# Attention with both heads' values in column halves and the softmax sums in column quarters

### What does this kernel compute?

```python
def _L0_attn_ref(x, gamma, Wq, Wkv, W_bilinear, Wo):
    ...
    xn = (x - mu) / jnp.sqrt(var + LN_EPS) * gamma
    q = xn @ Wq
    k, v = jnp.split(xn @ Wkv, 2, axis=-1)           # 16 heads of 64
    ...                                              # rotary on q and k
    kt = jnp.einsum('bhnd,hde->bhne', k, W_bilinear)
    sim = jnp.einsum('bhid,bhjd->bhij', q, kt)
    attn = jax.nn.softmax(sim, axis=-1)
    out = jnp.einsum('bhij,bhjd->bhid', attn, v)
    return out.transpose(0, 2, 1, 3).reshape(b, n, INNER) @ Wo

x = x + _L0_attn_ref(_layernorm(x), ...)             # x: 4 x 4096 x 1024
x = x + _L0_ffn_ref(_layernorm(x), ...)              # top 2 of 8 experts, 1024 -> 2048 -> 1024
```

### What was edited?

The values of both heads become two 64-column matmuls that write the two halves of the partitions of one bank (pb[4]). The ones are no longer beside the values (VT falls from 384 to 256); the sums come from matmuls with 32 columns of ones, in four column quarters of the other bank (pb[5]): two heads, even and odd steps. They are done for four steps at once, in every fourth step. VectorE adds the two quarters of each head at the end of a chunk; for that it makes four copies of 32 partitions and one addition, where it had made four copies of 64 partitions. The projections k, q, v, o and l are written as two 64-column matmuls each. In pairs 0 to 6 the pieces are placed by an account of each step's work, and one more step of each 32 may take them (the fourth); the exponentials have 11 buffers, not 7. `late`, the step in which a product with the values is made, starts one step earlier.

```diff
-NP = 7
-VT = 384
+NP = 11
+VT = 256
...
         def values_of(g, i):
 
-            return a_v[g][:, 2 * i * VT:(2 * i + 2) * VT].rearrange(
-                "p (b k f) -> p b k f", k=3, f=64)[:, :, 0:3:2, :]
+            return a_v[g][:, 2 * i * VT:(2 * i + 2) * VT]
...
-        FILLED = [off for off in range(6, 128) if off % 32 not in (1, 2, 3)]
+        FILLED = [off for off in range(6, 128) if off % 32 not in (1, 2)]
+        WORK = {"b": 2.0, "n": 2.0, "t": 2.5, "z": 1.5, "w": 1.0, "r": 0.5, "s": 0.5}
...
-                r = e.matmul(bank, w[:, piece * 128:(piece + 1) * 128],
-                             a_xnT[:, piece, i * 512:(i + 1) * 512],
-                             start=(piece == 0), stop=(piece == 7))
+                for h in range(2):
+                    r = e.matmul(bank[h * 64:(h + 1) * 64, :],
+                                 w[:, piece * 128 + h * 64:piece * 128 + (h + 1) * 64],
+                                 a_xnT[:, piece, i * 512:(i + 1) * 512],
+                                 start=(piece == 0), stop=(piece == 7))
             elif kind == "v":
                 g = group_of(q)
                 tile = 2 * i + piece // 4
                 if piece == 0 and i in (0, 8):
                     e.wait_ge(S["wvs"], g + 1)
                 for d in (piece % 4 * 2, piece % 4 * 2 + 1):
-                    r = e.matmul(bank[:, (tile % 2) * 256:(tile % 2 + 1) * 256],
-                                 a_xnT[:, d, tile * 128:(tile + 1) * 128],
-                                 a_wv[:, d * 256:(d + 1) * 256],
-                                 start=(d == 0), stop=(d == 7))
+                    for h in range(2):
+                        tok = tile * 128 + h * 64
+                        r = e.matmul(bank[h * 64:(h + 1) * 64,
+                                          (tile % 2) * 256:(tile % 2 + 1) * 256],
+                                     a_xnT[:, d, tok:tok + 64],
+                                     a_wv[:, d * 256:(d + 1) * 256],
+                                     start=(d == 0), stop=(d == 7))
             elif kind == "b":
...
-                return e.matmul(bank, a_aoT[:, piece * OWN + m * 128:piece * OWN + (m + 1) * 128],
-                                r_wo[:, piece * D + oh * 512:piece * D + (oh + 1) * 512],
-                                start=(piece == 0), stop=(piece == 6))
+                for h in range(2):
+                    tok = piece * OWN + m * 128 + h * 64
+                    r = e.matmul(bank[h * 64:(h + 1) * 64, :], a_aoT[:, tok:tok + 64],
+                                 r_wo[:, piece * D + oh * 512:piece * D + (oh + 1) * 512],
+                                 start=(piece == 0), stop=(piece == 6))
+                return r
...
-            return 5 + j * 28 // 31
+            return 4 + j * 29 // 31
...
+            if js == 0 and n:
+                e.wait_ge(S["aev"], n // 32)
             for hp in range(2):
-                if js == 0 and n:
-                    e.wait_ge(S["aev"], 2 * (n // 32 - 1) + hp + 1)
-                v0 = js * VT + p % 2 * 192 + hp * 64
-                r = e.matmul(pb[4 + hp], a_v[p // 2 % 2][:, v0:v0 + 128],
+                v0 = js * VT + p % 2 * 128 + hp * 64
+                r = e.matmul(pb[4][hp * 64:(hp + 1) * 64, :], a_v[p // 2 % 2][:, v0:v0 + 64],
                              a_p[n % NP][:, hp * 512:(hp + 1) * 512],
                              start=(js == 0), stop=(js == 31))
             r.then_inc(S["av"], 1)
+
+        def sums_pe(e, n):
+
+            js = n % 32
+            if n == 3:
+                e.wait_ge(S["v0e"], 16)
+            if js == 3 and n > 3:
+                e.wait_ge(S["sev"], n // 32)
+            for k in range(n - 3, n + 1):
+                for hp in range(2):
+                    part = (2 * hp + k % 2) * 32
+                    r = e.matmul(pb[5][part:part + 32, :], c_ones128b[:, 0:32],
+                                 a_p[k % NP][:, hp * 512:(hp + 1) * 512],
+                                 start=(k % 32 < 2), stop=(k % 32 >= 30))
+            r.then_inc(S["ss"], 1)
...
+        def own_work(off):
+            ks = [k for k in values_at(128 + off)]
+            return 1.5 + len(ks) + 0.5 * (len(ks) > 0) + 2.0 * sum(k % 4 == 3 for k in ks)
+
+        def spread(q, level):
+
+            steps, room, fill = [[] for _ in range(128)], 0.0, list(pieces_of(q))
+            for off in FILLED:
+                room += min(max(0.0, level - own_work(off)), 2.2)
+                while fill and room > 0.0:
+                    steps[off].append(fill.pop(0))
+                    room -= WORK.get(steps[off][-1][0], 1.0)
+            return steps, fill
...
-                return [list(itertools.islice(fill, pieces_due(p + 1, off)))
-                        for off in range(128)], list(fill)
+
+                level = 3.0
+                while spread(p + 1, level)[1]:
+                    level += 0.02
+                return spread(p + 1, level)
...
+                    for k in values_at(n):
+                        if k % 4 == 3:
+                            sums_pe(e, k)
             for n in (1024, 1025):
                 for k in values_at(n):
                     values_pe(e, k)
+            sums_pe(e, 1023)
...
+                    e.wait_ge(S["ss"], (n - NP) // 4 + 1)
...
-                if c == 31:
-
-                    e.tensor_copy(a_rec[0:64, :], pb[4][64:128, :]).then_inc(S["aev"], 2)
-                    return
-                e.tensor_copy(a_rec[0:64, :], pb[4][64:128, :])
-                e.tensor_copy(a_av[0:64, :], pb[4][0:64, :]).then_inc(S["aev"], 1)
-                e.tensor_copy(a_rec[64:128, :], pb[5][0:64, :])
-                e.tensor_copy(a_av[64:128, :], pb[5][64:128, :]).then_inc(S["aev"], 1)
+                if c < 31:
+                    e.tensor_copy(a_av, pb[4]).then_inc(S["aev"], 1)
+                e.wait_ge(S["ss"], 8 * (c + 1))
+
+
+                e.tensor_copy(a_rec[0:32, :], pb[5][32:64, :])
+                r = e.tensor_copy(a_rec[32:64, :], pb[5][0:32, :])
+                if c < 31:
+                    e.tensor_copy(a_rec[64:96, :], pb[5][96:128, :])
+                    r = e.tensor_copy(a_rec[96:128, :], pb[5][64:96, :])
+                else:
+                    e.wait_ge(S["aex"], 2)
+                r.then_inc(S["sx"], 1)
+                e.wait_ge(S["sx"], c + 1)
+                e.tensor_tensor(out=a_rec, in0=a_rec, in1=pb[5], op=ALU.add).then_inc(S["sev"], 1)
                 return
             part = slice((k - 1) * 128, k * 128)
-            e.wait_ge(S["aev"], 2 * c + 2)
-            if c == 31:
-                e.wait_ge(S["aex"], 3 if k == 4 else 1)
+            e.wait_ge(S["sev"], c + 1)
+            if k == 4:
+                if c < 31:
+                    e.wait_ge(S["aev"], c + 1)
+                else:
+                    e.wait_ge(S["aex"], 3)
```

More of the change, by code:

```diff
@@ L176, in build_nc @@
         a_v[0] = A.bf16(32 * VT)
-        assert A.off == base + 135 * KB
+        assert A.off <= base + 135 * KB
+        A.off = base + 135 * KB
         a_xnT = A.bf16(8 * SEQ).rearrange("p (d t) -> p d t", t=SEQ)
@@ L223, in build_nc @@
         n_xn = [A.bf16(D) for _ in range(4)]
-        n_x = [A.f32(D)]
+        n_x = [A.f32(D) for _ in range(3)]
         assert A.off <= p_off + NP * 2048
@@ L228, in build_nc @@
         A.off = v1_off
-        n_x += [A.f32(D) for _ in range(6)]
+        n_x += [A.f32(D) for _ in range(4)]
         assert A.off <= v1_end
-        def ones_of(g):
-            return a_v[g].rearrange("p (b f) -> p b f", f=192)[:, :, 64:128]
         def values_of(g, i):
-            return a_v[g][:, 2 * i * VT:(2 * i + 2) * VT].rearrange(
-                "p (b k f) -> p b k f", k=3, f=64)[:, :, 0:3:2, :]
+            return a_v[g][:, 2 * i * VT:(2 * i + 2) * VT]
         BEHIND, LAST = 7, 40
@@ L479, in unit_dve @@
                     e.wait_ge(S["ap"], 32)
-                    e.memset(ones_of(1), 1.0)
-                e.tensor_copy(values_of(g % 2, i), bank.rearrange(
-                    "p (b k f) -> p b k f", k=2, f=64)).then_inc(S["fe"], 1)
+                e.tensor_copy(values_of(g % 2, i), bank).then_inc(S["fe"], 1)
             elif kind == "b":
@@ L576, in end_piece_pe @@
                     e.wait_ge(S["quo"], 28)
-                return e.matmul(bank, a_aoT[:, piece * OWN + m * 128:piece * OWN + (m + 1) * 128],
-                                r_wo[:, piece * D + oh * 512:piece * D + (oh + 1) * 512],
-                                start=(piece == 0), stop=(piece == 6))
+                for h in range(2):
[4 more added lines that the diff above has]
+                return r
             if kind == "l":
                 e.wait_ge(S["quo"], 29 + m // 4)
-                return e.matmul(bank, a_aoT[:, 7 * OWN + m * 128:7 * OWN + (m + 1) * 128],
-                                r_wo[:, 7 * D + oh * 512:7 * D + (oh + 1) * 512],
-                                start=True, stop=True)
+                for h in range(2):
```

(16 more changed lines are left out.)

### Where does the old version spend its time?

The page is one execution under the profiler, slowest core; times in us unless marked ns, Lnnn a source line. Parts: engine busy times, 40 slices in busy tenths (PEclk is TensorE's granted clock), DMA queues, the critical chain, the costliest instruction groups (busy, mean ns, idle before and its releaser), DMA issues. The chain is left out here.

```text
span 2104.9 us, 33248 instructions; the slowest of 8 cores (2077.3 to 2104.9 us)
## 1 busy us (share of the span) xinstructions
PE 1851.7 (88%) x10552; PEld 809.4 (38%) x10552; DVE 809.9 (38%) x1589; ACT 1368.5 (65%) x1441; POOL 195.6 (9%) x259
## 2 busy tenths in 40 slices
PE   1879999999999998999999997878429999999997
PEld 1542332332332332332332222222116666666664
DVE  4853444444444444444444442456511112211122
ACT  4667898898898898898899896656213332233321
POOL 0110000010000010000010000010210011100111
PEclk9989999999999999999999999888759999999999
DMA  9534457466457457456458475232728667666522
GB/s 260 151 65 72 76 78 104 73 94 100 72 82 103 72 92 101 76 91 99 75 83 120 89 139 177 81 87 64 231 77 290 212 166 222 154 201 225 150 46 46
DMA packets 87412, 252.36 MB, mean 120 GB/s; under 512 B 26689, under 2 KB 45250, under 8 KB 84546
## 3 DMA queue, kind: packets, MB, share of 16 engines
q0 software_dynamic: 48624, 115.26, 36.4%
q1 hardware_dynamic: 34864, 69.56, 10.8%
q10 hardware_dynamic: 3746, 65.28, 7.9%
HBM read 274.00 MB, written 116.93 MB: 186 GB/s over the span
## 5 line engine op out<-in xcount | busy, mean ns | idle before, releaser
L1119 ACT ACTIVATE arena<-PB,arena 128x1024 bf16<-128x1024 f32 x1024 | 1105.7, 1116 | 238.4 <-PE PB L1032 221.6
L1049 PE MATMUL PB<-arena 128*128 128x512 bf16 x2048 | 622.8, 394 | 11.9 <-DVE arena L1160 7.5
L1032 PE MATMUL PB<-arena 64*128 64x512 bf16 x2048 | 407.7, 393 | 48.5 <-ACT arena L1119 44.2
L401 PE MATMUL PB<-arena 128*128 128x512 bf16 x768 | 245.5, 388 | 21.0 <-DVE arena L445 14.5
L1032 PEld LDWEIGHTS PB<-arena 64*128 64x128 bf16 x2048 | 103.3, 93 | 411.8 <-issue 410.6
L1460 PE MATMUL PB<-arena 128*128 128x288 bf16 x2048 | 252.3, 286 | 1.0 <-ACT arena L1409 1.0
L1049 PEld LDWEIGHTS PB<-arena 128*128 128x128 bf16 x2048 | 127.0, 98 | 256.4 <-issue 237.4
L1488 PE MATMUL PB<-arena 128*128 128x512 bf16 x1024 | 224.6, 379 | 0.0
L1435 ACT ACTIVATE arena<-PB,arena 128x288 bf16<-128x288 f32 x256 | 128.2, 501 | 144.3 <-PE PB L1460 141.1
L1531 DVE TENSOR_TENSOR arena<-arena,PB 128x512 f32<-128x512 f32 (+1 forms) x80 | 55.0, 688 | 431.3 <-PE PB L1488 409.3
L1460 PEld LDWEIGHTS PB<-arena 128*128 128x128 bf16 x2048 | 199.7, 98 | 54.1 <-issue 4.0
(11 more groups left out here) (133 smaller groups left out, 1085.7 us busy)
## 6 DMA issues: line engine op xcount, KB each, us to landing
w1h<-w1t POOLq DMA_DIRECT2D x64, 512.0 KB, 6.4
w2h<-w2t POOLq DMA_DIRECT2D x64, 512.0 KB, 6.6
arena<-w2h ACTq DMA_DIRECT2D x8, 4096.0 KB, 15.7
arena<-w1h ACTq DMA_DIRECT2D x7, 4096.0 KB, 12.4
arena<-x_roll SPq DMA_DIRECT2D x48, 512.0 KB, 5.7
arena<-arena SPq DMA_DIRECT2D x168, 64.0 KB, 3.6
xbuf<-blank POOLq DMA_DIRECT2D x8, 1290.0 KB, 12.6
arena<-xbuf SPq DMA_DIRECT2D x8, 1032.0 KB, 15.7
```

What stands on the lines that cost most here:

```text
L401: r = e.matmul(bank, w[:, piece * 128:(piece + 1) * 128], a_xnT[:, piece, i * 512:(i + 1) * 512], start=(piece == 0), stop=(piece == 7))
L1032: r = e.matmul(pb[(n % 2) * 2 + hp], a_kT[p % 2][hp * 64:(hp + 1) * 64, js * 128:(js + 1) * 128], a_qT[p % 2][hp * 64:(hp + 1) * 64, qc * ...
L1049: r = e.matmul(pb[4 + hp], a_v[p // 2 % 2][:, v0:v0 + 128], a_p[n % NP][:, hp * 512:(hp + 1) * 512], start=(js == 0), stop=(js == 31))
L1119: e.activation(out=a_p[n % NP], in_=PB[:, (n % 2) * 1024:(n % 2 + 1) * 1024], func=AF.Exp, bias=s_bias[:, p:p + 1]).then_inc(S["exp"], 1)
```

### How fast was the old version?

| | before |
|---|---|
| time, median of 3 (lowest to highest) | 2110.22 us (2103.47 to 2349.07) |
| the profiled execution's own time, its span | 2106.64 us, 2104.9 us |
| busy: TensorE matmul, weight load | 1851.7 us (88%), 809.4 us (38%) |
| busy: ScalarE, VectorE | 1368.5 us (65%), 809.9 us (38%) |
| exponentials, L1119: busy, mean of one, idle before | 1105.7 us, 1116 ns, 238.4 us (221.6 of it for the scores, L1032) |
| values, L1049: matmuls, first and last start | 2048, 150.2 and 1493.4 us |
| granted TensorE clock, 650 to 1000 us | 0.99 |
| granted TensorE clock, 1350 to 1450 and 1450 to 1520 us | 0.86, 0.78 |
| granted TensorE clock, 1520 to 2105 us | 0.95 |

### Did it help?

Faster: a run takes 2.7% less time than it did.

The changed kernel takes 2050.91 us (median; 2044.36 to 2283.13), the kernel before 2107.98 us (2103.47 to 2349.07). The ratio is 0.9726, 95% interval 0.9682 to 0.9770: about 57 us or 2.7% faster.

A forecast was written before the change was run, and what follows sets the result against it. TensorE and ScalarE were taken to share the attention's limit, heavy TensorE steps alternating with ScalarE-limited ones. From 2110 us, minus 81 (first seven pairs), minus 5 (last pair), plus 1 (last division), gave 2025 us, range 1990 to 2072.

The forecast's parts named there:

- Pairs of halves take what one matmul took: Attention projections: written as two 64-column halves they keep their price, a pair of halves taking what one matmul took.
- The doubt that 256-wide ones would suffer from twice the weight loads: Attention projections in halves: the 256-wide ones may suffer a little from twice the weight loads; no size given.
- They need no change of shape behind the values: Attention: projections in halves need no change of shape behind the values; a change was put at about 0.1 us.
- Values from 0.44 to 0.22, sums 0.54 in every fourth step, net 0.085 us a step of TensorE: Attention steps: values save 0.22 us, sums cost 0.135 a step; net 87 us of TensorE over 1024 steps.
- TensorE's mean step falls to 1.07, just under ScalarE's 1.08: Attention: TensorE's mean work per step falls from about 1.16 us to 1.07, just under ScalarE's busy 1.08.
- I take 1.15 us a step; 0.09 x 896 = 81 us for the first seven pairs: First seven pairs of attention: a step falls from 1.24 us to 1.15, some waiting kept, saving 81 us.
- The last pair gains about 10 us from values and gives half back to transposes and gates in another shape: Last attention pair, pieces placed as before: about 10 us gained from values, half given back, net 5 us shorter.
- The strongest way to slower, a clock of 0.78 through the attention: Attention: denser column work lowers the granted clock to 0.78, steps 1.33 us, kernel about 2185 us; slower by over 2%: 0.07.

### Why was the prediction right, and what it mis-sized?

The prediction was 2025 us, 85 us faster, with a range of 1990 to 2072; measured were 2050.91 us, 57 us faster. The direction, the mechanism and the range held; the size was too large by half. Of the missing 28 us the first seven pairs hold 13 (68 us in place of 81), the last pair 15 (10 us longer, where it should have been 5 shorter).

**The main cause of the gain.** TensorE was what most steps of the attention waited for, and the change takes the values from 0.44 us a step to 0.24, because two 64-column matmuls run at the same time, and pays for the sums with 0.54 us in every fourth step. With the pieces placed evenly as before, so that little but the columns was left of the change, the kernel took 2069.6 us, ratio 0.9815: some 39 of the 57 us. Placing the pieces by work brings the rest; alone, in the kernel before, it gave 2082.9 us, ratio 0.9884. By the length of a step in the first seven pairs, where the gain is made, the parts add up: 1.229 us before, 1.209 with the placement alone, 1.173 with the columns alone, 1.153 with both.

**"Pairs of halves take what one matmul took."** Right. Busy time of k and q was 245.5 us in 768 matmuls and is 239.3 in 1536; of v, 123.2 and 116.3. The doubt that 256-wide ones would suffer from twice the weight loads did not come true. The Trainium skill, TensorE: Matmul & The Clock Gate, section Measured speedup vs the span model, gives a speedup of 2.38 for three 32-column tiles. No run here has three; the trace shows the same kind of overlap for two tiles of 64 columns, 0.24 us where two whole matmuls took 0.44, and for four of 32, eight matmuls in 0.54 us.

**"They need no change of shape behind the values."** Right, and it mattered more than the sentence gave it weight: with k, q, v and the output projection whole again, the kernel took 2103.9 us, ratio 0.9971. Each step with such a piece then has one more change of shape, 0.10 us by the timeline (values to the next piece 0.34 us, not 0.24), and that eats what the columns bring. The halved projections save nothing themselves and decide whether the rest pays.

**"Values from 0.44 to 0.22, sums 0.54 in every fourth step, net 0.085 us a step of TensorE."** Values came out at 0.24, sums at 0.54, so the net is 0.20 - 0.135 = 0.065 us a step, 67 us over 1024 steps and not 87. TensorE's busy time says the same: 1.173 us a step before and 1.107 after between 650 and 1000 us. The 0.02 us by which the values missed their 0.22 lies between the last of them and the matmul that follows. This is the first term that was too large.

**"TensorE's mean step falls to 1.07, just under ScalarE's 1.08."** Neither number held. ScalarE's 1.08 was its busy time divided by the steps, and that counts an exponential that stands alone at its full 1.115 us; in a row without a gap one follows the other after 1.045 us (107 of them in 111.81 us, with seven eighths of the sums left out). TensorE's step fell to 1.107. So TensorE, not ScalarE, remained what the steps waited for, and the sums still show in the time: without seven eighths of them a step of the first seven pairs took (1119.4 - 148) / 896 = 1.084 us.

**"I take 1.15 us a step; 0.09 x 896 = 81 us for the first seven pairs."** The step after came out as taken: (1180.1 - 146.9) / 896 = 1.153 us. It was chosen between ScalarE's supposed pace and 1.24, not added up, and both numbers under it were off, so that it fits so closely is partly luck. The step before was wrong. 1.24 us was read from one stretch, 650 to 1000 us, and carried over to all seven pairs; their mean was (1247.5 - 146.2) / 896 = 1.229 us, because the seventh pair has no v projections (the last of them starts at 1083.3 us on core 0) and takes only 1.14 us a step. So the seven pairs gave 68 us.

**"The last pair gains about 10 us from values and gives half back to transposes and gates in another shape."** This step failed in its sign: the last pair got 10 us longer, 237.2 us where 226.8. The named cost was not there either, as transposes and gates in halves left the last pair at 239.8 us against 238.5 on the same chip. What the traces show beside the longer time is a lower granted clock. In the last pair TensorE has waits of 1 to 3 us in both kernels, for the rows that VectorE normalises before TensorE transposes them (L719, after L725) and for ScalarE's copy of what was transposed (L778, after L784). The prediction did not look at what comes after such a wait. Before, on core 0, TensorE's timeline is:

```profile
1325.94 0.37 PE L589 MATMUL PB<-arena 128*128 128x128 bf16 x2 [2.98 <-DVE arena L719]
1326.24 0.61 PE L1032 MATMUL PB<-arena 64*128 64x512 bf16 x2
1327.18 0.63 PE L1049 MATMUL PB<-arena 128*128 128x512 bf16 x1 [0.33 <-issue]
1327.61 1.06 PE L589 MATMUL PB<-arena 128*128 128x128 bf16 x8
1328.60 0.61 PE L1032 MATMUL PB<-arena 64*128 64x512 bf16 x2
1329.14 1.04 PE L1049 MATMUL PB<-arena 128*128 128x512 bf16 x4
1330.02 0.50 PE L589 MATMUL PB<-arena 128*128 128x128 bf16 x6
1330.45 0.39 PE L1032 MATMUL PB<-arena 64*128 64x512 bf16 x2
```

A score pair that takes 0.61 us and not 0.39 runs at the lower level of the clock, 1.2 in place of 2.4 GHz. Here it is back at 0.39 at 1330.45, 4.5 us after the wait ended. The waits of 1.47 and 1.66 us that follow there, at 1333.56 and 1337.71, leave it up. After the same wait, in the changed kernel, also on core 0:

```profile
1263.00 0.37 PE L595 MATMUL PB<-arena 128*128 128x128 bf16 x2 [3.01 <-DVE arena L725]
1263.30 1.04 PE L1070 MATMUL PB<-arena 128*32 128x512 bf16 x8
1264.28 0.61 PE L1038 MATMUL PB<-arena 64*128 64x512 bf16 x2
...
1268.22 0.61 PE L1038 MATMUL PB<-arena 64*128 64x512 bf16 x2
...
1271.38 0.49 PE L595 MATMUL PB<-arena 128*128 128x128 bf16 x6 [1.44 <-ACT arena L784]
1271.80 0.39 PE L1038 MATMUL PB<-arena 64*128 64x512 bf16 x2
...
1273.56 0.61 PE L1038 MATMUL PB<-arena 64*128 64x512 bf16 x2
...
1277.98 0.61 PE L1038 MATMUL PB<-arena 64*128 64x512 bf16 x2
1278.52 0.64 PE L1055 MATMUL PB<-arena 128*64 128x512 bf16 x2
1278.95 1.19 PE L579 MATMUL PB<-arena 128*64 128x512 bf16 x6
1280.07 0.39 PE L1038 MATMUL PB<-arena 64*128 64x512 bf16 x2
```

It returns by 1271.80, is low again at 1273.56 and still at 1278.52, and is back at 1280.07. The row of windows for 20 us from the end of that wait, for the kernel before and below it for the changed one (TensorE busy, weight load, VectorE, ScalarE, GpSimd, granted clock, DMA share, GB/s):

```profile
1326.00:1346.00 20.00, 15.89 (x111) 7.24 (x114) 4.55 (x14) 14.09 (x14) 0.00 (x0) 0.92 0.61 185
```

```profile
1263.00:1283.00 20.00, 16.79 (x118) 6.38 (x118) 3.86 (x12) 11.33 (x11) 0.00 (x0) 0.67 0.58 171
```

Over the whole last pair the granted clock is 0.92 on the median core before and 0.87 after, and TensorE's busy time there did not fall with the cheaper values: 186 us before, 189 after. The other kernels side with this. With the placement by work alone, which has no column halves, the clock was 0.89 to 0.93 by core and the last pair took 228.6 us; with even placement and the columns kept, 0.82 to 0.89 and 239.8 us; with the projections whole again and only values and sums in columns, 0.84 to 0.88 and 241.6 us, so the halves of the output projection are not the reason.

As an estimate: a clock of 0.92 is 16% of the time at half clock, 36 us of 227; 0.87 is 26%, 62 us of 237. The 26 us more at half clock cost up to 13 us, against 0.20 x 128 - 0.54 x 32 = 8 us that the columns save there, which comes to +5 of the measured +10. The run with seven eighths of the sums left out puts a bound on this: its clock in the last pair was as low, 0.85 on the median core, and yet that pair took 225.0 us, 2 less than before. The same estimate gives some 7 less there: 68 us at half clock, 32 more than before, cost up to 16, and the columns save 0.20 x 128 - 0.54 x 4 = 23. So a clock as low need not make the last pair longer than before; it takes the sums' work beside it, 12 us of the pair's time, and by the estimate some 5 us stay unexplained in both kernels. That the lower clock costs the last pair its gain, and that the columns are the reason for it, was read from the traces and not tested by a run of its own.

**The strongest way to slower, a clock of 0.78 through the attention.** It did not happen: between 650 and 1000 us the clock was 1.00. Within the attention the clock fell with the change only in the last pair.

### What carries over to other kernels?

Before splitting one matmul into column tiles, look at what stands next to it: a change of the array's shape cost 0.10 us here, as much as half of what the tiles saved, so neighbours are worth writing in the same shape even where that saves nothing by itself. When one stretch of a long stage is read for a step's length, divide the whole stage by its steps as well before multiplying. An engine's own pace is read from a row of its instructions without a gap, here 1.045 us, and not from its busy time divided by the steps, here 1.08, or from the length of one instruction, here 1.115. And where TensorE has waits of microseconds, as in the last pair here, look at the granted clock before counting on less work per step to make it shorter.

### What did the runs show of the hardware?

- Two matmuls of 128 rows by 64 columns into the two partition halves of one bank, with different moving operands, run together: 0.24 us from their start to the next group, where two whole ones took 0.44. Eight of 32 columns in four quarters took 0.54 us with a change of shape in it.
- Weight loads of 128x64 took 107 to 112 ns by their mean, those of 128x128 98 ns; the loads overlap (2048 of them before the values, busy 109.9 us) and no time was lost, even before moving operands of 256 columns (v projections 116.3 us in halves, 123.2 whole).
- Changing from 64 to 128 columns at the same height cost 0.10 us.
- Exponentials of 128x1024 lasted 1.115 us each and followed one another after 1.045 us.
- After equal waits of 3.0 us, TensorE's clock came back to its upper level after 4.5 us in one kernel and, but for one short return, only after 17 us in the other (one such place in each, granted clock over 20 us 0.92 and 0.67). This was not expected, and what decides it stays open.
